# Two row groups alternate in a graph-attention kernel: chunks of groups 0 and 1 share all eight PSUM banks, and group 2 carries both epilogues

## The diff under test

The first two groups are computed as one sequence of 16 chunks that alternates between them (`SEQ`). Group 0 has its sums in `acc`, group 1 in `aux`, both in the form with three matmuls for each block and node tile. All four keys of a group 1 chunk are made by ScalarE. TensorE keeps 13 terms of the node sum, and VectorE takes 19 steps. The row of scores comes in three DMA batches, the first one for group 1 alone. Adjacency loads follow the new order. The gather and completion of group 0 stand at the end of the joint part, and group 2 carries the turn, projection, residual and normalization of groups 0 and 1.

```diff
-SUMS = (2, 13, 15, 17, 19, 20, 21, 22, 22)
-BESIDE = (0, 0, 3, 3, 1, 1, 1, 1)
+SUMS = (2, 13)
+BESIDE = (0, 0, 2, 2, 2, 2, 2, 2, 2, 2, 2, 1, 0, 0, 0, 0)
+SCORED = (8, 10, 12, 14)
+
+SEQ = ((0, 0), (0, 1), (1, 0), (0, 2), (1, 1), (0, 3), (1, 2), (0, 4), (1, 3), (0, 5), (1, 4), (0, 6), (1, 5), (0, 7),
+       (1, 6), (1, 7))
+JOINT = len(SEQ)
+LOADS = ((0, 2), (1, 0), (0, 3), (1, 1), (0, 4), (1, 2), (0, 5), (1, 3), (0, 6), (1, 4), (0, 7), (1, 5), (1, 6), (1, 7))
...
+        def sums_of(g, b):
+
+            return aux[b] if isinstance(g, int) and g == 1 else acc[b]
...
-            for k, (lo, hi) in enumerate(((NB, NT * NB), (NT * NB, NJ))):
+            for k, (lo, hi) in enumerate(((NB, 2 * NB), (2 * NB, NT * NB), (NT * NB, NJ))):
                 sp.wait_ge(si_squared, k + 1)
                 for q in range(P // 32):
                     sp.dma_start(rows[q][lo:hi, :], si_squares[q * 32 + lo:q * 32 + hi, :]).then_inc(row_sent, 16)
                 sp.wait_ge(row_sent, 16 * (P // 32) * (k + 1))
                 sp.dma_start(s_row[:, lo * P:hi * P],
-                             s_dram[lo * P:hi * P].partition_broadcast(P)).then_inc(row_here, 16)
+                             s_dram[lo * P:hi * P].partition_broadcast(P)).then_inc(row_here[k], 16)
...
-            load_adj(0, range(2, NCH))
+            for g, c in LOADS:
+                load_adj(g, (c,))
...
             pool.wait_ge(lone_summed, 1)
-            for g in range(1, KEEP - 1):
+            load_adj(3, range(NCH))
+            deviations(0)
+            deviations(1)
...
+                if g == 1:
+                    end = CJ
...
-            for c in range(NCH - 1):
-                high_of_f(2 * c + 2)
-                high_of_f(2 * c + 3)
-                if c:
-                    if c == 1:
-                        act.wait_ge(sj_made, 2)
-                    keys(0, c + 1)
+            high_of_f(2)
+            high_of_f(3)
+            act.wait_ge(sj_made, 2)
+            act.wait_ge(row_here[0], 16)
+            for g, c in SEQ[2:]:
+                if g == 0:
+                    high_of_f(2 * c)
+                    high_of_f(2 * c + 1)
+                keys(g, c)
...
+                if g == 2:
+                    keys(g, 2)
+                    keys(g, 3)
+                    turned(0)
+                    for c in range(4, 7):
+                        keys(g, c)
+                    turned(1)
+                    centred(0)
+                    keys(g, 7)
+                    centred(1)
+                    return
...
-            act.wait_ge(row_here, 16)
-            for g in range(1, NG):
+            for b in range(NB):
+                high_part(0, b)
+            act.wait_ge(row_here[1], 16)
+            for g in range(2, NG):
...
-            scores_of(1).then_inc(cols_read, 1)
-            dve.wait_ge(cols_read, 1)
+            scores_of(1).then_inc(si_made, 1)
+            dve.wait_ge(si_made, 2)
+            dv.transpose(si_squares[:, :], s_cols[:, 0:NJ]).then_inc(si_squared, 1)
...
-                    j = SUMS[-1] + m
+                    j = SUMS[1] + m
...
-            for c in range(NCH - 1):
-                keys(0, c + 1, c + 1)
-                low_of_f(2 * c + 2)
-                node_sum(c + 1)
-                split_pos(0, c + 1, c + 1)
-                low_of_f(2 * c + 3)
-                split_neg(0, c + 1, c + 1)
-            dve.wait_ge(row_here, 16)
-            keys(1, 0, NCH)
+            def lone_first():
+                dve.wait_ge(lone_started, 1)
+                dv.tensor_copy(lone[:, 0:F], aux[3][:, 0:F]).then_inc(lone_made, 1)
+
+            for t, (g, c) in enumerate(SEQ[1:], 1):
+                if t == 2:
+                    dve.wait_ge(row_here[0], 16)
+                if g == 0:
+                    keys(g, c, t)
+                    low_of_f(2 * c)
+                node_sum(t)
+                split_pos(g, c, t)
+                if g == 0:
+                    low_of_f(2 * c + 1)
+                split_neg(g, c, t)
+                if t == 1:
+                    lone_first()
+                    dve.wait_ge(si_made, 3)
+                    dve.wait_ge(row_sent, 16 * (P // 32))
+                    dv.transpose(si_squares[:, :], s_cols[:, 0:NJ]).then_inc(si_squared, 1)
+                if t in SCORED:
+                    late_scores(SCORED.index(t))
+            dve.wait_ge(si_scored, 4)
+            dv.tensor_tensor(s_cols[:, early:NJ], si_raw[:, early:NJ], rs[:, early:NJ],
+                             ALU.mult).then_inc(si_late, 1)
+            dve.wait_ge(row_here[1], 16)
+            keys(2, 0, JOINT)
+            gather(0, [0], False)
+            gather(0, [1], False)
+            gather(0, [2, 3], False)
+            dve.wait_ge(lone_summed, 1)
+            dv.tensor_tensor(lone[:, 0:F], acc[0][:, 0:F], lone[:, 0:F], ALU.add).then_inc(lone_made, 1)
+            dve.wait_ge(lone_made, 2)
+            complete(0, False)
+            dve.wait_ge(si_late, 1)
+            dve.wait_ge(row_sent, 2 * 16 * (P // 32))
+            dv.transpose(si_squares[:, :], s_cols[:, 0:NJ]).then_inc(si_squared, 1)
 
...
-                gather(g - 1, [1], paired)
-                gather(g - 1, [2, 3], paired)
+                gather(g - 1, [0], not second)
...
-                if not paired:
-                    dve.wait_ge(lone_summed, 1)
-                    dv.tensor_copy(lone[:, 0:F], aux[3][:, 0:F]).then_inc(lone_made, 1)
-                    dve.wait_ge(lone_made, 1)
-                complete(g - 1, paired)
+                complete(g - 1, not second)
                 for c in range(2, NCH):
                     keys(g, c, t + c)
...
-                        low_normal(g - 1)
-                    if isinstance(g, int) and g == 1 and 2 <= c < 6:
-                        late_scores(c - 2)
-                    if isinstance(g, int) and g == 1 and c == 6:
-                        dve.wait_ge(si_scored, 4)
-                        dv.tensor_tensor(s_cols[:, early:NJ], si_raw[:, early:NJ], rs[:, early:NJ],
-                                        ALU.mult).then_inc(si_late, 1)
-                        dve.wait_ge(si_late, 1)
-                        dve.wait_ge(row_sent, 16 * (P // 32))
-                        dv.transpose(si_squares[:, :], s_cols[:, 0:NJ]).then_inc(si_squared, 1)
+                    if not second:
+                        if c == 4:
+                            residual(g - 1)
+                        if c == 6:
+                            low_normal(g - 1)
+                    elif c == 4:
+                        residual(0)
+                    elif c == 6:
+                        low_normal(0)
+                        residual(1)
+                    elif c == 7:
+                        low_normal(1)
...
+                        to = sums_of(g, b)
+                        mm(to[:, 0:2 * W], dp, XA[:, j, :, :].rearrange("p k w -> p (k w)"),
                            start=first, stop=end, skip_group_check=True)
-                        if not isinstance(t, int) and b < PAIRED:
...
+                        elif g == 2:
+                            pe.wait_ge(u_made, NB + b + 1)
...
             first_chunk()
-            for c in range(1, NCH):
-                chunk(0, c, c)
-                sum_hn(SUMS[c], SUMS[c + 1])
-            pe.wait_ge(hsum_steps, sum(BESIDE))
-            mm(aux[3][:, 0:F], ones[:, :], hsum[:, :], start=False, stop=True,
-               skip_group_check=True).then_inc(lone_summed, 1)
+            for t, (g, c) in enumerate(SEQ[1:], 1):
+                if t == 2:
+                    pe.wait_ge(lone_made, 1)
+                if t == JOINT - 1:
+                    pe.wait_ge(u_made, 1)
+                    pe.wait_ge(hsum_steps, sum(BESIDE))
+                    mm(acc[0][:, 0:F], ones[:, :], hsum[:, :], start=True, stop=True,
+                       skip_group_check=True).then_inc(lone_summed, 1)
+                chunk(g, c, t)
             pe.wait_ge(w_here, 48)
-            with pe.Fori(1, NG) as g:
+
+            def second_group(c):
+                if c == 1:
+                    pe.wait_ge(u_made, 2 * NB)
+                    turn(0)
+                if c == 2:
+                    project(0)
+                if c == 3:
+                    pe.wait_ge(x1_made, 1)
+                    turn(1)
+                if c == 4:
+                    project(1)
+
+            for c in range(NCH):
+                chunk(2, c, JOINT + c)
+                second_group(c)
+            with pe.Fori(3, NG) as g:
                 for c in range(NCH):
                     chunk(g, c, g * NCH + c)
                     if c == 1:
```

More of the change, by code:

```diff
@@ L148, in gat_sum_kernel @@
         u = sb("u", [P, NB * W], F32)
-        v = sb("v", [P, PAIRED * W], F32)
+        v = sb("v", [P, NB * W], F32)
         uT = sb("uT", [P, IG], F32)
@@ L152, in gat_sum_kernel @@
         rv = sb("rv", [P, NB], F32)
+        rv1 = sb("rv1", [P, NB], F32)
         gst = sb("gst", [P, NB * 6], F32)
```

(152 more changed lines are left out.)

## What the kernel has to compute

```python
def _L0_gnn_ref(x, adj, W, a):          # N = 4096 nodes, 128 features
    h = x @ W.T
    a1, a2 = (a[:F_OUT], a[F_OUT:])
    s_i = h @ a1
    s_j = h @ a2
    e = jax.nn.leaky_relu(s_i[:, None] + s_j[None, :], negative_slope=0.2)
    att = jnp.where(adj > 0, e, jnp.asarray(NEG_INF, dtype=e.dtype))
    att = jax.nn.softmax(att, axis=1)
    h_prime = att @ h
    return h_prime
...
h = jnp.maximum(_layernorm(x, axis=-1), 0.0)
x = x + _L0_gnn_ref(h, adj, L0_gnn_W, L0_gnn_a)
h = jnp.maximum(_layernorm(x, axis=-1), 0.0)
x = x + _L1_gnn_ref(adj, h, adj, L1_gnn_W, L1_gnn_b)   # relu((adj*adj @ h) @ W + b)
return x
```

## The kernel as it stood

| what | value |
|---|---|
| time, median of 3 runs | 392.6 us |
| the profiled execution: its time, its span | 392.65 us, 390.8 us |
| busy in the span: PE, DVE, ACT, POOL | 378.0, 228.8, 199.5, 73.2 us |
| 30 to 50 us: DVE busy, ACT busy, PE busy | 19.9, 20.0, 18.8 of 20 us |
| 60 to 70 us: DVE, ACT, PE | 9.5, 7.2, 10.0 of 10 us |
| chain from 35 to 39 us: VectorE key 0.40, four low halves 1.05, node_sum steps 0.27 and 0.36, pos 0.68, four low halves 0.83, neg 0.70 us | |
| chain at 22.7 us: four high halves on ScalarE | 1.16 us |
| gather steps of VectorE (L636, L647), one each | 348, 347 ns |
| writes of scores to DRAM issued from | 21.0 us |
| read of the broadcast row for groups 1 and 2, issued, to landing | 27.3 us, 8.7 us |
| first column of normalized scores ready (nsj, L553, starts) | 15.1 us |

### Its profile

How to read it: one execution, slowest core, us unless ns; L and a number is a source line. 1 busy time by engine, 2 the same in 40 slices (tenths; PEclk the granted TensorE clock), 3 DMA queues, 4 the chain that set the end, 5 groups by cost and what they waited for, 6 DMA issues and landing times.

```text
span 390.8 us, 8519 instructions
## 1 busy us (share of the span) xinstructions
PE 378.0 (97%) x3299; PEld 300.3 (77%) x3299; DVE 228.8 (59%) x744; ACT 199.5 (51%) x434; POOL 73.2 (19%) x137
## 2 busy tenths in 40 slices
PE   3998999999999999999999999999999999999996
PEld 2987899989989988988988988986545554554596
DVE  5989999888768768768768768764210310110112
ACT  4999987576596586686686686642200000000010
POOL 3951220151240140101221130010432000000000
PEclk9999999999999999999999999999999999999999
DMA  7699999729999399105688674000199991000000
GB/s 242 59 106 140 108 108 108 81 72 146 107 107 107 30 88 107 20 0 52 56 80 73 62 70 37 0 0 0 14 107 106 124 125 40 27 27 2 27 29 29
DMA packets 15327, 27.57 MB, mean 71 GB/s; under 512 B 1992, under 2 KB 2888, under 8 KB 15176
## 3 DMA queue, kind: packets, MB, share of 16 engines
q0 software_dynamic: 11520, 20.98, 55.3%
q1 hardware_dynamic: 3496, 6.24, 4.8%
q10 hardware_dynamic: 288, 0.07, 0.1%
HBM read 88.08 MB, written 2.11 MB: 231 GB/s over the span
## 4 chain that ended last, share of the span: by engine, by line
PE 91%; DVE 7%; DMA 1%; ACT 1%; issue 0%; SPq 0%; DVEq 0%
PE aux L969 28%; PE acc L884 28%; PE aux L887 19%; PE acc L892 5%; PE acc L890 4%; DVE XAB L584 2%; PE acc L952 2%; PE aux L925 2%; DMA x<-x_dram 1%; DVE M L515 1%; PE aux L919 1%; DVE neg L625 1%; DVE st L499 1%; PE acc L825 1%; DVE pos L618 1%
## 5 line engine op out<-in xcount | busy, mean ns | idle before, releaser
L884 PE MATMUL acc<-XAB,pos 128*128 128x258 f16 x1008 | 225.1, 273 | 2.2 <-DVE neg L625 2.2
L887 PE MATMUL aux<-XAB,neg 128*128 128x258 f16 x672 | 151.0, 272 | 0.0
L382 ACT ACTIVATE key<-s_row,bsj 128x512 fp8e4<-128x512 f32 x192 | 123.6, 710 | 32.9 <-DVE neg L625 32.8
L884 PEld LDWEIGHTS acc<-XAB,pos 128*128 128x128 fp8e4 x1008 | 98.4, 98 | 11.9 <-DVE neg L625 2.7
L969 PE MATMUL aux<-M,h 128*128 128x512 fp8e4 x384 | 84.2, 379 | 0.0
L892 PE MATMUL acc<-XAB,neg 128*128 128x129 f16 x336 | 74.9, 223 | 0.0
L890 PE MATMUL acc<-XAB,neg 128*128 128x129 f16 x336 | 73.7, 219 | 0.0
L887 PEld LDWEIGHTS aux<-XAB,neg 128*128 128x128 fp8e4 x672 | 65.4, 97 | 8.0
L969 PEld LDWEIGHTS aux<-M,h 128*128 128x128 f16 x384 | 37.5, 98 | 43.5
L618 DVE TENSOR_TENSOR pos<-M,key 128x512 uint32<-128x512 uint32 x64 | 44.2, 691 | 38.3 <-PE acc L892 27.9
L791 DVE TENSOR_TENSOR tt<-acc,b 128x128 f32<-128x128 f32 x32 | 7.3, 284 | 90.6 <-PE acc L952 90.6
(11 more groups left out here) (103 smaller groups left out, 307.2 us busy)
## 6 DMA issues: line engine op xcount, KB each, us to landing
M<-adj_dram POOLq DMA_DIRECT2D x64, 256.0 KB, 12.0
XAB<-adj_dram POOLq DMA_DIRECT2D x16, 256.0 KB, 18.9
x<-x_dram SPq DMA_DIRECT2D x8, 256.0 KB, 4.5
out_dram<-x SPq DMA_DIRECT2D x7, 256.0 KB, 2.3
s_row<-s_dram SPq DMA_DIRECT2D x1, 1280.0 KB, 7.1
s_row<-s_dram SPq DMA_DIRECT2D x1, 512.0 KB, 8.7
out_dram<-x SPq DMA_DIRECT2D x1, 128.0 KB, 1.7
out_dram<-x SPq DMA_DIRECT2D x2, 64.0 KB, 1.8
```

The costliest lines, as they stand in the source:

```text
L382: last = a(key[:, o + k * IG:o + (k + 1) * IG].bitcast(F8), s_row[:, g * IG:(g + 1) * IG], ACT.Relu, bias=bsj[:, j:j + 1], scale=BIG, satu ...
L884: mm(acc[b][:, 0:2 * W], dp, XA[:, j, :, :].rearrange("p k w -> p (k w)"), start=first, stop=end, skip_group_check=True)
L887: last = mm(aux[b][:, 0:2 * W], dn, XB[:, j, :, :].rearrange("p k w -> p (k w)"), start=first, stop=end, skip_group_check=True)
```

## Expected

The prediction took TensorE to bound the kernel almost everywhere. A 2.8 us gain against 3.8 us of waits, handovers and transpose gave 392.6 - 2.8 + 3.8 = 393.6 us, range 389.9 to 396.8.

## Timing with the edit

| | before | after |
|---|---|---|
| median | 392.6 us (392.32 to 392.74, 4 runs) | 397.6 us (397.09 to 398.26, 4 runs) |
| profiled execution: time, span | 392.65 us, 390.8 us | 397.09 us, 395.2 us |
| mean granted TensorE clock | 0.999 | 0.995 |
| PE, DVE, ACT, POOL busy | 378.0, 228.8, 199.5, 73.2 us | 378.1, 227.6, 203.3, 72.3 us |

What follows compares the result with a forecast made beforehand.

Steps and rivals of the forecast that it cites:

- the joint part frees 2.8 us: Groups 0 and 1 computed as one sequence: 2.8 us would be gained on TensorE alone.
- nine node-sum terms: Joint part, TensorE: nine node-sum terms of 0.28 us each removed from the path, 2.5 us.
- two waits for neg: Joint part: TensorE's second and third waits for VectorE's neg shrink, about 0.9 us; the first, before the second chunk, stays.
- group 1 in the three-matmul form: Joint part, TensorE: a paired group takes 3.55 us a chunk, so group 1's eight chunks cost 0.6 us more.
- 0.8 us of waits: Joint part: VectorE's about 6.9 us per chunk pair against TensorE's 7.24, above that where late scores fall; 0.8 us added.
- the early transpose: Start of the kernel: the transpose for the first row delays VectorE's chain at 15 us by 0.2 us.
- The row of scores for group 1: Start of the joint part: the first row could land after 31 us and delay chunk (1, 0) by 1 to 3 us.
- The handover to group 2: End of joint part: VectorE's gather(0), node sum's end, complete(0) and a transpose precede split(2, 0) and gather(1); 1.4 us late.
- The handover to group 3: Second epilogue, in group 2: residual(1), GpSimd, centred(1), then keys(3, 0), split and gather(2), some 1.4 us late at group 3.
- The way to the faster side that was given: Both handovers hide in unseen slack, only 0.8 us and 0.2 us remain: 390.8 us; faster overall was given 0.38.

## Afterwards

### Why the prediction was wrong

**The main cause of the outcome.** The changed kernel is slower because the normalization of group 1 stands, in program order, ahead of the keys and the bank-freeing steps for group 3, and has to wait itself for VectorE's residual and GpSimd's deviations. TensorE waits 4.5 us there and then runs 2.8 us at half clock. With only that normalization (ScalarE's and VectorE's part of it) moved into group 3, the same kernel took 391.7 us instead of 397.6: the whole loss and more.

**What bounds the kernel, and the gain.** The forecast was that TensorE bounds nearly everything and that the joint part frees 2.8 us of it: nine node-sum terms (2.5 us) and two waits for neg (0.9 us), less 0.6 us for group 1 in the three-matmul form. This held: group 2 began at 86.5 us instead of 89.5, although TensorE had just waited 1.3 us and the turn and projection of group 0, 1.4 us, had moved behind that point, so the joint part gained 3.0 + 1.3 - 1.4 = 2.9 us. With complete(0), which finishes the sums of group 0, moved behind the gather of group 1 and the normalization of group 1 moved into group 3, the kernel took 390.8 us against 392.6.

**Waits inside the joint part, and the first row.** The forecast added 0.8 us of waits, because VectorE's 6.9 us of work for two chunks come close to TensorE's 7.24 us and pass them where the late scores fall, and 0.2 us for the early transpose. Neither came: TensorE waited for neg once, 0.7 us before its second chunk, and that chunk started at 30.37 us, against 30.42 before. The row of scores for group 1, which was feared to land after 31 us, was read from 19.3 us, not 27.3, and landed at 28.1; ScalarE's keys of the third chunk waited 0.3 us for it and TensorE not at all. It was close, though: with complete(0) moved, the profiled execution had the row at 29.1 us, and that cost TensorE 0.6 us one chunk later.

**The handover to group 2.** The forecast had VectorE's steps at the end of the joint part, complete(0) among them, free the banks of group 2 1.4 us too late; TensorE waited 1.3 us. With complete(0) placed behind the gather of group 1 the wait was gone, and the kernel took 396.6 us.

**The handover to group 3: the step that failed.** The chain was named rightly: group 1's residual on VectorE, its deviations on GpSimd, its normalization centred(1) on ScalarE, then the keys, the split and the gather that TensorE needs for group 3. But it was sized at "some 1.4 us late", and it was 4.5. The pieces were not priced one by one. From the split of chunk (2, 6) at 106.4 us to the first matmul at 122.3 it takes 15.9 us: GpSimd's three tiny operations on 128x4 elements are 2.9 us of that (its power alone 1.5 us), centred(1) 2.6, and ScalarE makes six keys, 3.8 us, before the first high part, where only three are needed for the next chunk. TensorE's work for group 2 ends at about 117.8 us, that is 4.5 us earlier. ScalarE goes through its instructions in order, so the idle 5.5 us ahead of centred(1) could not be used for the keys behind it. The Trainium skill says the same of this queue: in "TensorE: Matmul & The Clock Gate", section "Architectural detail: the array is 16× 32×32, not 1× 128×128", ScalarE and VectorE are strict first-in, first-out. The trace agrees: the keys of chunk (3, 0), whose row had landed at 103.1 us and whose buffer was free from 107.9, started at 116.99 us, behind centred(1) and one exponential of 0.2 us. With the normalization moved into group 3 they started at 108.9 us.

**The term that was missing: the clock.** The forecast held no price for what a long wait leaves behind. Behind 4.5 idle us the granted clock was 0.51 for 2.8 us, 1.4 us lost; with the wait filled by 36 matmuls that nothing reads it stayed at 1.00, and the kernel took 396.1 us instead of 397.6. The Trainium skill has this rule in "TensorE: Matmul & The Clock Gate", section "What's actually happening": the array's clock is halved by default, and activity releases it. The trace agrees: behind the wait there are 0.21 us from matmul to matmul in place of 0.11.

With the measured sizes the sum reads 392.6 - 2.9 + 1.3 + 4.5 + 1.4 = 396.9 us, against 397.6 measured. The two misses, the second handover and the clock, were worth 3.1 and 1.4 us; the 1.0 us of early waits and transpose that did not come took a part of them back. The profiled execution was the fastest of its runs (397.09 us), which covers 0.5 of the 0.7 us that are left; the other runs were not traced. Their mean granted clock, 0.995 to 0.996, was that of the profiled one, so a longer slow stretch is not where their share lies; the rest stays open. The way to the faster side that was given, that both handovers hide in slack, did not happen. That its 390.8 us is also what the kernel took with both pieces moved is chance: that way counted 1.0 us of early waits, and in the run these were not there.

### What to carry to other kernels

When two epilogues are merged into one stage, write down the chain of the second one engine by engine and add each piece, the small GpSimd operations too, up to the first instruction of the next stage that stands behind it in any engine's order; average load of the engines did not show it here: ScalarE was busy for only 57% of the time from 110 to 120 us. Put what nobody waits for soon behind what the bounding engine needs next: the same instructions, moved by one stage, changed 397.6 us into 391.7. And price a wait of TensorE of several microseconds above its length, since the clock can be halved behind it.

### What the runs showed of the hardware

The lower clock behind a wait had no fixed length: behind 4.5 us it lasted 2.8 us, behind 4.1 us (complete(0) moved) some 5.4 us (an estimate: the 2.7 us lost, at half speed), and behind 1.3 us there was none. GpSimd took 0.2 to 0.9 us for a simple operation on 128x4 elements and 1.0 to 1.8 us for its power on the same few elements. A simple operation on 128x32 elements took 0.22 us in the same trace, so the number of elements is not what sets these times, and they are not steady.
